# Dense stages in one f32 matmul instead of three f16 ones, and half of a search's counts on ScalarE

## The chip, the cores and the metric

The program runs on the eight cores of one Trainium2 chip. Each core has five engines with their own instruction streams: TensorE (PE; its weight loads are listed apart as PEld), VectorE (DVE), ScalarE (ACT), GpSimd (POOL) and SyncE (SP, which here only issues DMA). They meet through semaphores: an instruction waits until a counter has reached a value. TensorE writes to PSUM (eight banks), everything else lies in SBUF. The metric is the device time in microseconds of the slowest core.

## What is computed

Two layers, each an attention and a feed-forward block, with residual sums and layer norms in front of each block (x is 2 x 1024 tokens of 128 features; four cores share one batch entry). The parts that matter:

```python
# layer 0, feed-forward: 8 experts, top 2 of sigmoid gates (the kernel runs it twice, before and after attention 0)
h = gelu(einsum('nd,edf->enf', u, W1) + b1)            # 128 -> 512
outs = einsum('enf,efd->end', h, W2) + b2              # 512 -> 128
out = einsum('ne,end->nd', gates, outs)

# layer 1, feed-forward: expert 0 has the weights w, experts 1..7 all have pw(w)
a = abs(w); s = sort(a.ravel())
thr_bot, thr_top = s[k - 1], s[n - k]                  # k = n * 0.05
tier = where(a >= thr_top, -1.0, where(a <= thr_bot, 1.0, 0.0))
pw = w + 0.8 * w * tier
```

The attentions are causal softmax attentions with 16 heads (head size 8 in layer 0, 64 in layer 1).

## The kernel before

The order of the work on every core is: expert stage 0 (8 experts, 1024 tokens), attention 0, expert stage 1 (the same experts again), mixed stage 0 (the 2 distinct experts of layer 1), attention 1, mixed stage 1 (256 tokens of its own). Each engine's code is written out in that order; nothing is scheduled by a planner. Norms run on VectorE (`norm_vector`), the normalised tokens are transposed by TensorE and copied out of PSUM by ScalarE (`split_scalar`).

**Expert stages.** The work is cut into units: unit n = 4e + q is a quarter q of the 512 hidden features of expert e. `ffn_tensor` issues for each n: `hidden(n + 2)` (128 features x 1024 tokens, two moving tiles of 512 columns, into banks 0 to 3 by turns), every second unit one tiny matmul for the search, at some units a part of the bias, then `outputs(n)` (8 token tiles, 128 x 128 x 128 each, accumulated in banks 6 and 7 over an expert's four units). `ffn_scalar` does the gelu of unit n; `ffn_vector` adds an expert's result to x, weighted by the gate (`combine`).

A dense product is done by `three` (L274): both operands are held as a high and a low f16 part, and high x high, low x high and high x low are accumulated. So each operand has to be split. Tokens: uH (ScalarE) and uL (VectorE). Hidden values: ScalarE writes the gelu twice, in f32 (L517) and in f16 (L518), and the difference is made half on VectorE (L555, semaphore `split`), half on GpSimd (L431, `splitp`). Weights: GpSimd and, for the first expert, ScalarE and VectorE split them in stage 0; SyncE stores the halves in DRAM (`kept_halves`) and stage 1 loads them from there.

**The search.** The four thresholds of `pw` (bottom and top of two matrices) are found bit by bit: 32 rounds r, each counting how many of the 65,536 magnitudes lie below a candidate. In a round VectorE makes the candidates (`cand`), counts in four passes over 128 x 512 (L1125, with `accum_out`), TensorE adds the partitions with a ones matmul (L1163, 128 x 4, bank 5, semaphore `tot`), and VectorE compares and sets the bit (L1102, L1103). Rounds 0 to 14 ride in expert stage 0, 15 to 19 in attention 0, 20 to 31 in expert stage 1. At round 16 the keys change from the high to the low 16 bits (`low_keys`, L1109 and L1113).

**Attention 0** has 80 score units u (20 cells of 4 heads). In slot i TensorE does, in this order, `score(i + 4)`, some `maxima` (they have ended by slot 50), half of the `values` of the cell before, and at the slots of `TOTALS_AT` = {53, 60, 64, 68, 72} the ones matmul of a search round, at those of `PIECE_SLOTS` = {53, 61, 63, ...} transposes of a result (`tokens`), which VectorE divides (`divide`). Scores have two PSUM buffers: `score(u)` waits for the exp of u - 2 (L788). ScalarE only does the exps, one per unit (L924). VectorE runs a search round's compare and counts at the slots of `COUNTS_AT` = {51, 54, 61, 65, 69, 73}.

**After expert stage 1** GpSimd makes the changed weights from the thresholds in a chain of steps (`perturb_gpsimd`, 28 steps with the f16 splits), beside the norms of mixed stage 0 on VectorE; it starts when its last gelu split (L431) is done.

Of the kernel before, what the change touches and what calls it, by code (L numbers as in the profile page):

```python
# [25 lines left out]
P = 128  # L26
# [9 lines left out]
E0 = 8  # L36
# [71 lines left out]
def build(nc, a):  # L108
    with ExitStack() as ctx:
# [36 lines left out]
        gT = uT[0:E0, :]  # L146
# [8 lines left out]
        WSLOTS = 3  # L155
        wf = sb("wf", [P, 2, 2, DFF], F32)
        ws = sb("ws", [P, WSLOTS, 2, 2, DFF], F16)
        kept = nc.dram_tensor("kept_halves", (E0, P, 4 * DFF), F16, kind="Internal").ap()
        kept_sem = [sem(f"kept{j}") for j in range(WSLOTS)]
# [16 lines left out]
        cnt = sb("cnt", [P, NS], F32)  # L176
        below = sb("below", [P, NS], F32)
# [8 lines left out]
        m1H = sb("m1H", [P, E1, DFF], F16)  # L186
        m1L = sb("m1L", [P, E1, DFF], F16)
        m2H = sb("m2H", [P, E1, FC * D], F16)
        m2L = sb("m2L", [P, E1, FC * D], F16)
# [20 lines left out]
        def carve(spec):  # L210

            out, at = {}, 0
            for name, n, dt in spec:
# [8 lines left out]
        ff = carve([("h", HB * TOK, F32), ("hH", HB * TOK, F16), ("hL", HB * TOK, F16),  # L222
                    ("u2", TOK, F32), ("hT", TOK, F32), ("t0", DFF, F32), ("t1", DFF, F32), ("t2", DFF, F32)])
        u2 = ff.u2.rearrange("p (t d) -> p t d", t=T)
        fh, fhH, fhL = (v.rearrange("p (s n) -> p s n", s=HB) for v in (ff.h, ff.hH, ff.hL))
# [57 lines left out]
        def norm_call(norms, calls, fulls, tk=EVERY, more=0):  # L283

            return record(u=nsem.u, tr=nsem.tr, hi=nsem.hi, full=nsem.full, lo=nsem.lo, tk=tk,
                          u0=T * norms + more, c0=NCH * calls, f0=NCH * fulls)
# [53 lines left out]
        def split_scalar(act, n, full):  # L340

            for c in range(n.tk.chunks):
                s, w = n.tk.columns(c), n.tk.width
                act.wait_ge(n.tr, n.c0 + c + 1)
                if full:
                    nc.scalar.activation(uT[:, s], bank[c][:, 0:w], ACT.Copy).then_inc(n.full, 1)
                nc.scalar.activation(uH[:, s], bank[c][:, 0:w], ACT.Copy).then_inc(n.hi, 1)
# [11 lines left out]
        def ffn_sems(k):  # L359
            names = "h1 act split y x"  # L360
            bias = dict(gT=bsem.gT, gTs=bsem.gTs, b2=bsem.b2, xb=bsem.xb, c0=NCH * k)
            if k >= 2:
                return sems(f"f{k}", names, **bias)
            return sems(f"f{k}", names + " whi wfirst wsplit splitp",
                        wload=[sem(f"f{k}_wload{j}") for j in range(WSLOTS)], **bias)

        splits = sems("splits", "hi")
        POOL_HALF = EVERY.chunks - 1

        def split_units(e):  # L370
            return [(w, part) for w in range(2) for part in ("hi", "lo")]

        def load_expert(sp, f, e):

            if e >= 2:
                sp.wait_ge(*split_done(0, f, e - 2))
            sp.dma_start(wf[:, e % 2, :, :].rearrange("p w n -> p (w n)"), a["W"][e]).then_inc(f.wload[e % 2], 16)

        def keep_halves(sp, f, e):

            sp.wait_ge(*split_done(0, f, e))
            sp.dma_start(kept[e], ws[:, e % WSLOTS, :, :, :].rearrange("p w h n -> p (w h n)")
                         ).then_inc(kept_sem[e % WSLOTS], 16)

        def load_halves(sp, f, e):

            if e >= WSLOTS:
                sp.wait_ge(f.y, NCH * FC * (e - WSLOTS + 1))
            sp.dma_start(ws[:, e % WSLOTS, :, :, :].rearrange("p w h n -> p (w h n)"), kept[e]
                         ).then_inc(f.wload[e % WSLOTS], 16)  # L390

        def split_done(call, f, e):

            if call == 1:
                return f.wload[e % WSLOTS], 16 * (e // WSLOTS + 1)
            return (f.wfirst, 1) if e == 0 else (f.wsplit, e)

# [9 lines left out]
        def ffn_gpsimd(pool, call, f):  # L407
# [9 lines left out]
            def split_lo(e, w):  # L417
# [3 lines left out]
                if w == 1:  # L421
                    i.then_inc(f.wsplit, 1)
# [1674 lines left out]
```

## Time and profile before

| | |
|---|---|
| median of 3 runs | 650.85 us (646.55 to 658.7) |
| the profiled execution, its time | 645.81 us |
| its span on the slowest core (core 7) | 644.1 us |
| spans of the eight cores | 632.9 to 644.1 us |
| mean granted TensorE clock, core 7 | 0.879 of full |
| busy, share of the span | PE 77%, PEld 45%, DVE 78%, ACT 52%, POOL 37% |
| chain that ended last, by engine | DVE 41%, PE 41%, ACT 10%, issue 5% |

Expert stage 0 takes up roughly 14 to 141 us of the span, attention 0 to 339 us, expert stage 1 to 462 us, mixed stage 0 to 522 us, attention 1 to 620 us, mixed stage 1 the rest. A row of the timeline starts with the start and the duration in us; matmuls are pipelined, so their pace is read from the starts of neighbouring rows and not from their durations. An f32 matmul leaves two records (and two weight loads), which is why an x16 row of L606 is eight matmuls.

### The profile page before, as it was taken

To read this page: it belongs to the slowest core of one execution; us is meant where nothing else is said; L and a number is where in the kernel's file an instruction comes from. 1 tells how busy PE (TensorE), PEld (TensorE's weight loads), DVE (VectorE), ACT (ScalarE), POOL (GpSimd) and SP (SyncE) were. 2 spreads that over 40 slices of the span, in tenths; PEclk is the share of its full clock that TensorE was granted. 3 is DMA by queue.
4 is the path that set the end of the run, shared out by engine and by line. 5 is a ranking of instruction groups with operands and counts; after the bars stand their busy time and mean duration, and the time that the engine had idled before them with its cause. 6 is when DMAs were issued, how large, how long until landed. Compare 5 with 4: busy or idle time off the path is not lost.

```text
span 644.1 us, 11161 instructions; the slowest of 8 cores (632.9 to 644.1 us)
## 1 busy us (share of the span) xinstructions
PE 494.4 (77%) x4352; PEld 292.0 (45%) x4352; DVE 504.7 (78%) x1282; ACT 332.8 (52%) x398; POOL 241.1 (37%) x273
## 2 busy tenths in 40 slices
PE   3689888844598989998876889888437776879857
PEld 2356666531222333333334566665315542546745
DVE  6779988997597787878756899888995787678663
ACT  2636556621371645556543666566226603746825
POOL 3445757558000212223210444354692430727300
PEclk9989989995755999999796899999958898879996
DMA  6312220020300000000000011110003002122000
GB/s 169 131 38 95 68 66 34 34 99 0 83 16 1 1 2 1 2 2 1 1 2 0 1 66 35 34 35 1 9 1 91 1 1 60 40 50 52 2 2 8
DMA packets 12086, 21.44 MB, mean 33 GB/s; under 512 B 3321, under 2 KB 6274, under 8 KB 11906
## 3 DMA queue, kind: packets, MB, share of 16 engines
q1 hardware_dynamic: 12034, 20.73, 11.4%
q8 instruction: 34, 0.56, 0.4%
q14 instruction: 18, 0.15, 0.1%
HBM read 11.64 MB, written 4.33 MB: 25 GB/s over the span
## 4 chain that ended last, share of the span: by engine, by line
DVE 41%; PE 41%; ACT 10%; issue 5%; DMA 2%; SPq 0%; POOL 0%; DVEq 0%; ACTq 0%
DVE mx L999 7%; PE psum L277 6%; PE psum L278 6%; PE psum L279 6%; DVE x L540 6%; PE psum L839 5%; PE psum L819 5%; DVE arena L555 5%; DVE miss L1125 3%; DVE u L320 3%; ACT arena L517 3%; ACT arena L518 3%; PE psum L796 3%; DVE mx L1725 2%; ACT arena L924 2%
## 5 line engine op out<-in xcount | busy, mean ns | idle before, releaser
L431 POOL TENSOR_TENSOR arena<-arena 128x512 f16<-128x512 f32 x64 | 88.3, 1380 | 139.2 <-ACT arena L518 136.3
L517 ACT ACTIVATE arena<-psum,b 128x1024 f32<-128x1024 f32 (+1 forms) x80 | 84.1, 1051 | 96.4 <-PE psum L279 96.3
L999 DVE TENSOR_REDUCE mx<-psum 128x1 f32<-128x512 f32 (+1 forms) x192 | 96.7, 553 | 29.8 <-PE psum L823 25.5
L277 PE MATMUL psum<-ws,arena 128*128 128x128 f16 x512 | 91.2, 221 | 31.8 <-DVE x L540 20.7
L924 ACT ACTIVATE arena<-psum 128x1024 f32<-128x1024 f32 (+1 forms) x80 | 73.3, 939 | 63.0 <-PE psum L796 62.6
L555 DVE TENSOR_TENSOR arena<-arena 128x512 f16<-128x512 f32 (+2 forms) x80 | 73.4, 921 | 36.2 <-ACT arena L518 35.8
L279 PE MATMUL psum<-ws,arena 128*128 128x128 f16 x512 | 91.3, 221 | 0.0
L278 PE MATMUL psum<-ws,arena 128*128 128x128 f16 x512 | 91.2, 221 | 0.0
L518 ACT ACTIVATE arena<-psum,b 128x1024 f16<-128x1024 f32 (+1 forms) x80 | 83.6, 1045 | 0.0
L958 POOL TENSOR_SCALAR_AFFINE_SELECT arena<-arena 128x256 f32<-128x256 f32 (+1 forms) x80 | 29.8, 373 | 142.3 <-ACT arena L924 142.1
L819 PE MATMUL psum<-arena 96*128 96x512 f16 (+1 forms) x192 | 65.5, 389 | 16.3 <-ACT arena L940 6.6
L277 PEld LDWEIGHTS psum<-ws,arena 128*128 128x128 f16 x512 | 52.6, 103 | 44.6 <-issue 29.1
L277 PE MATMUL psum<-uH,ws 128*128 128x512 f16 x128 | 51.5, 402 | 1.1 <-ACT arena L518 1.1
L278 PEld LDWEIGHTS psum<-ws,arena 128*128 128x128 f16 x512 | 50.6, 99 | 1.9 <-issue 0.5
L278 PE MATMUL psum<-uH,ws 128*128 128x512 f16 x128 | 51.4, 401 | 0.0
L279 PE MATMUL psum<-uL,ws 128*128 128x512 f16 x128 | 51.2, 400 | 0.0
L279 PEld LDWEIGHTS psum<-ws,arena 128*128 128x128 f16 x512 | 50.6, 99 | 0.0
L335 PE MATMUL psum<-ident,u 128*128 128x128 f32 x42 | 14.2, 429 | 47.4 <-DVE u L320 47.1
L796 PE MATMUL psum<-arena 128*128 128x512 f16 (+3 forms) x192 | 46.0, 339 | 3.1 <-ACT arena L924 2.7
L819 PEld LDWEIGHTS psum<-arena 96*128 96x128 f16 x192 | 15.7, 100 | 67.5 <-DVE mx L999 57.1
L1125 DVE TENSOR_SCALAR_CACHE_REDUCE miss<-key_in,cand 128x512 uint16<-128x512 uint16 x64 | 44.8, 742 | 0.6
L540 DVE SCALAR_TENSOR_TENSOR x<-psum,gw,x 128x128 f32<-128x128 f32 x144 | 39.0, 342 | 2.9 <-PE psum L279 2.9
(302 smaller groups left out, 1142.2 us busy)
## 6 DMA issues: line engine op xcount, KB each, us to landing
wf<-in_W SPq DMA_DIRECT2D x8, 512.0 KB, 5.7
kept_halves<-ws SPq DMA_DIRECT2D x8, 512.0 KB, 2.9
ws<-kept_halves SPq DMA_DIRECT2D x8, 512.0 KB, 3.5
arena<-arena SPq DMA_DIRECT2D x24, 128.0 KB, 2.4
arena<-arena SPq DMA_DIRECT2D x24, 64.0 KB, 2.0
arena<-in_PJ SPq DMA_DIRECT2D x2, 512.0 KB, 5.7
x<-in_x SPq DMA_DIRECT2D x1, 512.0 KB, 3.8
arena<-mrow SPq DMA_DIRECT2D x20, 2.0 KB
```

The lines of the kernel that those rows point to most:

```text
L277: pe.matmul(out, lH, rH, start=start, stop=False, skip_group_check=skip)
L278: pe.matmul(out, lL, rH, start=False, stop=False, skip_group_check=skip)
L279: return pe.matmul(out, lH, rL, start=False, stop=stop, skip_group_check=skip)
L431: nc.gpsimd.tensor_tensor(fhL[:, n % HB, s], fh[:, n % HB, s], fhH[:, n % HB, s], ALU.subtract).then_inc(f.splitp, 1)
L517: nc.scalar.activation(dst, pre, func, bias=bias)
L518: nc.scalar.activation(dstH, pre, func, bias=bias).then_inc(f.act, 1)
L540: m = nc.vector.scalar_tensor_tensor(out=xs[:, tt, :], in0=out_bank(e, c, tk)[:, t * D:(t + 1) * D], scalar=gw[:, e, tt:tt + 1], in1=xs[:, ...
L555: nc.vector.tensor_tensor(fhL[:, n % HB, 0:half], fh[:, n % HB, 0:half], fhH[:, n % HB, 0:half], ALU.subtract).then_inc(f.split, 1)
L796: m = nc.tensor.matmul(scores[u_ % 2][:, c:c + w_], km0[:, HG * gi + j, kt * P:(kt + 1) * P], q0[:, gi, q:q + w_], start=True, stop=True)
L819: m = nc.tensor.matmul(o_, q0[0:TERMS, gi, t * P:(t + 1) * P], km0[0:TERMS, HG * gi + j, (t - i0 - nb + 1) * P:(t - i0 + 1) * P], start=Tr ...
L924: nc.scalar.activation(p0[:, s % 2, j, 0:WIDTH[w]], scores[u_ % 2][:, 0:WIDTH[w]], ACT.Exp, scale=float(DH0) ** -0.5).then_inc(n.exp, 1)
L999: m = nc.vector.reduce_max(mx0[:, j, t, s_:s_ + 1], b[:, c_:c_ + nb * P], AX_X)
```

## The change

1. The dense products of the two expert stages and the two mixed stages are one matmul with f32 operands. Tokens are kept as uT (f32) only, the gelu is written once (f32), expert weights are loaded as f32 into four slots in both stages; all splits, the kept halves in DRAM and the `split` semaphores go. Attentions still use `three`. The changed weights are made in f32 (24 steps), and GpSimd's only work in expert stage 1 is now that chain, with no gelu split ahead of it.
2. Of a round's four counts, the two of the second matrix (columns 1 and 3) go to ScalarE: a Sign activation with `accum_out`, with `edge` = candidate - 0.5 as its bias, so that the sum of the signs gives the count. TensorE's ones matmul waits for both engines; the ranks of those columns are rewritten to fit sums of signs. A new semaphore `cand` tells ScalarE that `edge` is there.
3. `combine` of expert e runs at VectorE's unit 4e + 4 instead of 4e + 5.

```diff
-                    m = three(pe, hidden_bank(n, tk)[:, c, :], (hH[:, w], hL[:, w]),
-                              (uH[:, tk.columns(c)], uL[:, tk.columns(c)]), True, True)
+                    m = nc.tensor.matmul(hidden_bank(n, tk)[:, c, :], wh[:, w], uT[:, tk.columns(c)],
+                                         start=True, stop=True)
...
-                        m = three(pe, b[:, t * D:(t + 1) * D],
-                                  (fhH[:, n % HB, r], fhL[:, n % HB, r]), (oH[:, w], oL[:, w]),
-                                  q == 0 and t == 0, q == FC - 1 and t == tk.per_chunk - 1, skip=True)
+                        m = nc.tensor.matmul(b[:, t * D:(t + 1) * D], fh[:, n % HB, r], wo[:, w],
+                                             start=q == 0 and t == 0, stop=q == FC - 1 and t == tk.per_chunk - 1,
+                                             skip_group_check=True)
...
-                nc.scalar.activation(dst, pre, func, bias=bias)
-                nc.scalar.activation(dstH, pre, func, bias=bias).then_inc(f.act, 1)
+                nc.scalar.activation(dst, pre, func, bias=bias).then_inc(f.act, 1)
                 if n < len(gate):
                     gate[n]()
                 weighted_bias(n)
+                if search is not None and n >= 3:
+                    search((n - 3) // 2, (n - 3) % 2)
...
-                dve.wait_ge(f.act, n + 1)
-                nc.vector.tensor_tensor(fhL[:, n % HB, 0:half], fh[:, n % HB, 0:half],
-                                        fhH[:, n % HB, 0:half], ALU.subtract).then_inc(f.split, 1)
...
                     nc.scalar.activation(p0[:, s % 2, j, 0:WIDTH[w]], scores[u_ % 2][:, 0:WIDTH[w]],
                                          ACT.Exp, scale=float(DH0) ** -0.5).then_inc(n.exp, 1)
+                    if u_ - 1 in COUNTS_AT:
+                        for part in range(2):
+                            search(COUNTS_AT[u_ - 1], part)
...
+        def search_scalar(act, rounds):
+
+            def slot(m, part):
+                r = rounds[0] + m
+                if r < rounds[1]:
+                    j = 2 * part + 1
+                    act.wait_ge(srch.cand, r + 1)
+                    nc.scalar.activation(miss[:, j, :].bitcast(F16), keys(r, j), ACT.Sign, scale=-1.0,
+                                         bias=edge[:, part:part + 1], accum_out=cnt[:, j:j + 1]).then_inc(srch.signs, 1)
+            return slot
...
+                    nc.vector.tensor_scalar(edge[:, :], against[:, 1::2], -0.5, None, ALU.add).then_inc(srch.cand, 1)
...
                     pe.wait_ge(srch.cnt, r + 1)
+                    pe.wait_ge(srch.signs, 2 * (r + 1))
                     nc.tensor.matmul(bank[5][:, 0:NS], ones[:, :], cnt[:, :], start=True, stop=True).then_inc(srch.tot, 1)
```

ScalarE in attention 0, slots 48 to 63, before; `t0_s` is the score's semaphore, and every row is exps:

```order
L924 ACTIVATE arena<-psum 128x1024 [waits t0_s] x3
L924 ACTIVATE arena<-psum 128x1024 [waits t0_s,t0_pv]
L924 ACTIVATE arena<-psum 128x1024 [waits t0_s] x3
L924 ACTIVATE arena<-psum 128x512 [waits t0_s,t0_pv]
L924 ACTIVATE arena<-psum 128x512 [waits t0_s] x3
```

The same place in the change; `srch_cand` is VectorE's word that `edge` is there, and L859 is the exp:

```order
L859 ACTIVATE arena<-psum 128x1024 [waits t0_s,t0_pv]
L1043 ACTIVATE miss,cnt<-m2a,edge 128x512 [waits srch_cand] x2
L859 ACTIVATE arena<-psum 128x1024 [waits t0_s] x3
L1043 ACTIVATE miss,cnt<-key_in,edge 128x512 [waits srch_cand] x2
L859 ACTIVATE arena<-psum 128x512 [waits t0_s,t0_pv]
L859 ACTIVATE arena<-psum 128x512 [waits t0_s] x3
```

After the exps of units 52, 55, 62, 66 and 70, ScalarE's stream now has two Sign passes that wait for VectorE, and the next exp stands behind them.

TensorE over one unit pair of expert stage 0 in the change; L402 is `hidden`, L421 `outputs`, L1119 the ones matmul:

```order
L402 MATMUL psum<-uT,ws 128x512 [waits f0_act]
L402 MATMUL psum<-uT,ws 128x512
L1119 MATMUL psum<-cnt,ones 128x4 [waits srch_signs,srch_cnt]
L421 MATMUL psum<-ws,arena 128x128 [waits f0_act]
L421 MATMUL psum<-ws,arena 128x128 x7
L402 MATMUL psum<-uT,ws 128x512 [waits f0_act,wload1]
L402 MATMUL psum<-uT,ws 128x512
L421 MATMUL psum<-ws,arena 128x128 [waits f0_act]
```

Where a unit had 6 matmuls of 512 columns and 24 of 128 with waits on `split` and `splitp`, it has 2 and 8, and waits for the gelu itself.

## Rows read from the trace of the kernel before

**Rows 1.** Groups by line: the gelu; last columns: busy us, mean ns, idle before.
```profile
L517 ACT ACTIVATE arena<-psum,b 128x1024 f32<-128x1024 f32 x72 | 80.3, 1116 | 94.6 <-PE psum L279 94.6
```

**Rows 2.** Windows: length, busy PE, PEld, DVE, ACT, POOL (instructions), clock, DMA share, GB/s.
```profile
344.00:352.00 8.00, 8.00 (x31) 5.72 (x31) 5.04 (x22) 3.83 (x8) 0.00 (x0) 0.50 0.00 0
378.00:384.00 6.00, 6.00 (x69) 4.48 (x67) 4.81 (x14) 4.84 (x6) 3.33 (x2) 1.00 0.00 0
...
309.00:313.00 4.00, 4.00 (x17) 1.65 (x18) 3.90 (x12) 1.02 (x1) 0.41 (x1) 0.50 0.02 4
```

**Rows 3.** Timeline of TensorE, first and last dense matmuls of both expert stages.
```profile
17.26 0.58 PE L277 MATMUL psum<-uH,ws 128*128 128x512 f16 x1
138.85 0.22 PE L279 MATMUL psum<-ws,arena 128*128 128x128 f16 x1
349.17 0.59 PE L277 MATMUL psum<-uH,ws 128*128 128x512 f16 x1
460.05 0.22 PE L279 MATMUL psum<-ws,arena 128*128 128x128 f16 x1
```

**Rows 4.** Timeline of TensorE at full clock inside a unit: pace of f16 matmuls.
```profile
94.97 0.38 PE L279 MATMUL psum<-uL,ws 128*128 128x512 f16 x1
95.19 0.22 PE L277 MATMUL psum<-ws,arena 128*128 128x128 f16 x1
95.25 0.22 PE L278 MATMUL psum<-ws,arena 128*128 128x128 f16 x1
```

**Rows 5.** Timeline of TensorE, f32 matmuls: eight of 128 columns; four of 512, side by side.
```profile
513.17 2.05 PE L606 MATMUL psum<-b,uT 2*128 2x128 f32 x16
515.15 0.23 PE L277 MATMUL psum<-m2H,arena 128*128 128x128 f16 x1
...
303.33 1.07 PE L839 MATMUL psum<-arena 128*32 128x512 f32 x8
```

**Rows 6.** Groups by line, ScalarE: a 128 x 512 pass with a bias operand.
```profile
L1592 ACT ACTIVATE arena<-psum,bqs 128x512 f16<-128x512 f32 x4 | 2.7, 687 | 3.0 <-PE psum L279 2.9
```

**Rows 7.** Timeline of ScalarE, attention 0: the exp of unit 53.
```profile
293.59 1.02 ACT L924 ACTIVATE arena<-psum 128x1024 f32<-128x1024 f32 x1 [0.22 <-PE psum L796]
```

**Rows 8.** Timeline of VectorE, attention 0: last maximum, round 15 taken, candidate of round 16.
```profile
295.51 0.28 DVE L990 TENSOR_SCALAR mrow<-psum 32x128 f16<-32x128 f32 x1 [0.70 <-PE psum L808]
...
301.24 0.15 DVE L1099 TENSOR_TENSOR rank<-rank,psum 128x4 f32<-128x4 f32 x1
...
305.88 0.17 DVE L1122 TENSOR_SCALAR cand<-low 128x4 f32<-128x4 f32 x1
```

**Rows 9.** Timeline of TensorE, attention 0: scores (L796) and search totals (L1163), slots 51 to 61.
```profile
296.41 1.00 PE L796 MATMUL psum<-arena 128*128 128x512 f16 x4
...
299.82 0.38 PE L1163 MATMUL psum<-cnt,ones 128*128 128x4 f32 x2
...
300.54 0.38 PE L796 MATMUL psum<-arena 128*128 128x512 f16 x1
...
...
308.98 0.56 PE L1163 MATMUL psum<-cnt,ones 128*128 128x4 f32 x2 [2.32 <-DVE miss L1125]
309.40 1.01 PE L796 MATMUL psum<-arena 128*128 128x512 f16 x3
```

**Rows 10.** Timeline of GpSimd: the last step of the weight chain.
```profile
483.05 1.16 POOL L1230 TENSOR_TENSOR m2L<-arena,m2H 128x512 f16<-128x512 f32 x1
```

**Rows 11.** Timeline of VectorE: norm of mixed stage 0, a gelu split, norm of attention 1.
```profile
467.18 7.03 DVE L320 TENSOR_SCALAR u<-x,mv,nrm 128x128 f32<-128x128 f32 x8
...
499.79 7.78 DVE L555 TENSOR_TENSOR arena<-arena 128x1024 f16<-128x1024 f32 x2 [0.71 <-ACT arena L518]
...
525.48 3.51 DVE L320 TENSOR_SCALAR u<-x,mv,nrm 128x128 f32<-128x128 f32 x8
```

**Rows 12.** Timeline of TensorE, mixed stage 1: two `hidden` starts in sequence.
```profile
637.20 0.42 PE L277 MATMUL psum<-uH,m1H 128*128 128x256 f16 x1
...
638.48 0.42 PE L277 MATMUL psum<-uH,m1H 128*128 128x256 f16 x1
```

More of the change, by code:

```diff
@@ L151, in build @@
         b2_1 = sb("b2_1", [E1, D], F32)
[L155 to L159, printed above, removed]
+        WSLOTS = 4
+        ws = sb("ws", [P, WSLOTS, 2, DFF], F32)
         NS = 4
@@ L176, in build @@
         cnt = sb("cnt", [P, NS], F32)
+        edge = sb("edge", [P, 2], F32)
         below = sb("below", [P, NS], F32)
@@ L281, in build, with norm_call @@
         nsem = sems("norm", "u tr hi full lo")
-        def norm_call(norms, calls, fulls, tk=EVERY, more=0):
+        def norm_call(norms, trs, halves, fulls, tk=EVERY, more=0):
             return record(u=nsem.u, tr=nsem.tr, hi=nsem.hi, full=nsem.full, lo=nsem.lo, tk=tk,
-                          u0=T * norms + more, c0=NCH * calls, f0=NCH * fulls)
+                          u0=T * norms + more, t0=NCH * trs, c0=NCH * halves, f0=NCH * fulls)
         def norm_early(dve, n, src, *seen):
@@ L359, in ffn_sems @@
         def ffn_sems(k):
-            names = "h1 act split y x"
+            names = "h1 act y x"
             bias = dict(gT=bsem.gT, gTs=bsem.gTs, b2=bsem.b2, xb=bsem.xb, c0=NCH * k)
[L362 to L390, printed above, removed]
@@ new lines, in ffn_sems, with load_expert, loaded @@
+            return sems(f"f{k}", names, **bias)
+        wload = [sem(f"wload{j}") for j in range(WSLOTS)]
+        def load_expert(sp, call, fs, e):
+            k = E0 * call + e
+            if k >= WSLOTS:
+                c_, e_ = divmod(k - WSLOTS, E0)
+                sp.wait_ge(fs[c_].y, NCH * FC * (e_ + 1))
+            sp.dma_start(ws[:, e % WSLOTS, :, :].rearrange("p w n -> p (w n)"), a["W"][e]).then_inc(wload[e % WSLOTS], 16)
+        def loaded(call, e):
+            return wload[e % WSLOTS], 16 * (E0 // WSLOTS * call + e // WSLOTS + 1)
@@ L454, in hidden @@
                 e, q = divmod(n, FC)
-                (hH, hL), _ = weights(e)
+                wh, _ = weights(e)
                 if ne == E0 and q == 0:
@@ L470, in outputs @@
                 e, q = divmod(n, FC)
-                _, (oH, oL) = weights(e)
+                _, wo = weights(e)
                 if ne == E1 and n == FC:
@@ L1060, in attn0_vector @@
             add()
-        srch = sems("srch", "cnt tot done few")
+        srch = sems("srch", "cand cnt signs tot done few")
         HIGH_BITS, LOW_BITS = 15, 16
@@ L1961, in _ @@
                 transpose_tensor(pe, m.n, u)
-                pe.wait_ge(m.n.lo, m.n.c0 + m.n.tk.chunks)
-                pe.wait_ge(ptb.lo, 2)
+                pe.wait_ge(m.n.full, m.n.f0 + m.n.tk.chunks)
+                pe.wait_ge(load.mix, 16 * 4)
                 ffn_tensor(pe, m.f, E1, m.n.tk, mix_weights, bias_tensor(pe, m.f, m.g, E1, m.n.tk, b2_1),
```

157 lines of the change are left out of this document (47 added, 110 removed).

## The prediction

> **What bounds the kernel now.** I read the page first: PE and DVE share the chain that ended last about evenly, so no engine bounds the whole and each stage is to be read by itself. Then the timeline of PE, stage by stage. In expert stage 1 the first dense matmul starts at 349.17 and the last at 460.05, 110.9 us for 32 units, 3.47 us each; in stage 0 it is 17.26 to 139.07, 121.8 us, 3.81 us each [rows 3]. Inside a unit f16 matmuls follow at one per 0.215 us with 512 columns and one per 0.055 us with 128 [rows 4], so a unit's own PE work is 6 x 0.215 + 24 x 0.055 = 2.61 us: in both stages PE waits about a quarter to a third of the time, for the gelu splits on VectorE and GpSimd and for VectorE's counts queued around them. The windows show a granted clock of 1.00 (2.4 GHz) in the dense part and 0.50 (1.2 GHz) at a stage's beginning, after PE has had little to do [rows 2].
>
> **The f32 matmul.** What counts is a unit's PE work after the change: 2 matmuls of 512 columns and 8 of 128. Eight f32 matmuls of 128 columns take 515.15 - 513.17 = 1.98 us, 0.248 each [rows 5]; they have few rows but load all 128 weight columns, so I take them as they are. That is 4.5 times the f16 pace, against 3 for `three`. For 512 columns with full weights there is no row. Lower bound: four times 0.215, 0.86. Upper bound: four narrow ones side by side take at most 1.07 together [rows 5]. I take 0.87, near the lower, because the extra over a factor 4 in the 128-column case (0.03 per matmul) looks like a fixed cost per matmul that long columns hide. A unit is then 2 x 0.87 + 1.98 = 3.72 us, between 2 x 0.86 + 8 x 0.215 = 3.44 (128 columns at exactly four f16 passes: 0.215) and 2 x 1.07 + 1.98 = 4.12.
>
> **Who waits in an expert stage then.** ScalarE has one gelu, 1.12 us [rows 1], and one Sign pass per unit; a 128 x 512 pass with a bias operand takes 0.69 us [rows 6]. That is 1.8 us in 3.7. VectorE got through its work in 3.5 us a unit and loses half of its counts and all gelu splits. So PE bounds the stage. The new wait of the ones matmul on ScalarE: the two Sign passes follow the gelus of units 2m+3 and 2m+4, and the total is asked for only after `hidden(2m+5)`; when a combine holds the candidates up by 2 us, the gelu behind the Sign is late by 1 us and its `outputs` are still a unit and a half away. I cost it at nothing; it begins to cost when ScalarE needs over about 3.5 us per unit.
> PE work per stage: 32 x 3.72 = 119.0; the ones matmuls, two short records each as the f32 ones above, 0.25 x 15 = 3.8 or x 12 = 3.0; the bias's eight f32 products and eight transposes about 3.0; the beginning at half clock costs half of 2.8 us, 1.4 [rows 2, 3]. Stage 0: 127.2 against 121.8, **+5.4**. Stage 1: 126.4 against 110.9, **+15.5**. Between the bounds of the unit the two together are +3 to +46.
> What falls away: the weight splits on GpSimd, the store and load of halves, one gelu write, all under PE's time in the new balance, so nothing more. Weight loads are as large as before (512 KB each) and come up to four experts ahead.
>
> **A rule that speaks against the change's clock.** In the densest stretches of before, PE busy all of 6 us, the granted clock is 1.00 [rows 2], and all eight cores are in that stage together; I take full clock for the sum. The Trainium skill (TensorE: Matmul & The Clock Gate, section "Seeing it yourself") says that once three cores of a die run dense matmuls a current limit takes the die's clock to 13/16. By the row the two stages cost +21 us, by the rule 56 us more; it is a rival below.
>
> **Attention 0.** Here the change puts a wait in ScalarE's stream, and what is queued behind it is the next exp, for which `score` two units on waits.
> Round 15: VectorE is free at 295.79 [rows 8], so `edge` is there at about 296.1. ScalarE, which did exp 53 at 293.59 [rows 7], now waits until then, does two Sign passes (1.4) and exp 53 until 298.5; score 55 started at 296.41 [rows 9]: +2.1.
> Round 16: the total of round 15 is at 299.82 [rows 9], about 302.1 now. VectorE takes it after a divide at 303.5 (301.24 before [rows 8]), does one step more, `low_keys` and the candidate, which took from 301.24 to 305.88 + 0.17 [rows 8], and `edge`: 308.8. Two Sign passes to 310.2, exp 56 to 310.8. Score 58, at 300.54 before [rows 9], waits for exp 56: **+10.3**. From there to the next total lie 6.1 us of work (300.54 to 308.98 less the wait of 2.32), so it comes at 316.9, where it was at 308.98 because it waited 2.32 us for VectorE's four counts [rows 9]. That wait is now covered: net +7.9 at this point.
> Rounds 17, 18, 19: total seen after 0.3, four short steps 0.8, two Sign passes 1.4, exp 1.0: the next score comes 3.5 us after the total and came 0.42 after it (308.98 to 309.40 [rows 9]). 3 x 3.1 = +9.3. The buffers are two deep, so nothing of this is won back.
> Clock: after the one 2.3 us wait of before, the clock stands at 0.50 from 309 to 313 [rows 2], 4 us of PE work at half pace, 2 us lost. After the change there are four waits longer than that. If each leaves the same, 4 x 2 less the 2 of before: +6.
> Attention 0: 7.9 + 9.3 + 6 = **+23.2**. Bounds: with half the Sign price and no more cold stretches than before, +12; with the clock down from the first of these waits to the end of the stage, +35.
>
> **Mixed stages.** The GpSimd chain runs until 484.2 [rows 10], and beside it VectorE's eight L320 take 7.03 us, where they take 3.51 alone [rows 11]. The chain loses four steps (3.9 us with gaps) and starts as soon as VectorE's last small counts are done, about 3 us earlier relative to the stage's end. I give the norms 2.5 us less and the two uL splits with their wait 1.9: -4.4. In the units, two L555 took 7.78 us [rows 11] where others take 1.2 each, about 5.5 us of stall that goes, and 8 units cost 1.1 us more each: -5.5 + 9, of which I take 1 off for the other splits. Mixed stage 0: **-2**.
> Mixed stage 1 is at half clock, a unit is 638.48 - 637.20 = 1.28 us [rows 12], all PE. At half clock its matmul of 256 columns goes from 0.64 to 0.88 and two of 128 from 0.64 to 1.0: +0.6 x 8 = 4.8, less about 2.3 for splits out of the chain: **+2.5**.
>
> **Sum.** 5.4 + 15.5 + 23.2 - 2 + 2.5 = +44.6 on the profiled run's 645.8 us (span 644.1): 690.4. The median shown is 5 us above that execution; I take 690.
>
> **Rivals.**
> *The clock is limited.* PE is busy without a break for 2 x 125 us on eight cores. If the granted clock then stands near 0.81, as the page of the Trainium skill would have it, 250 us of work takes 58 more: about 748. For it: the PE duty rises from about three quarters to nearly all. Against it: 6 us fully busy at 1.00 [rows 2] within a stage of such stretches. 10%.
> *The f32 matmul is cheaper with full rows* (this one ends on the other side). If the 0.248 comes from the narrow operand and a full f32 matmul needs only two f16 passes, a unit is 1.9 us of PE, ScalarE's 1.8 and the waits between the engines decide, and it comes out near 2.4: 64 units at 2.4 are 154 us against 232.7, -79, and with attention +23 about 590. It decides below about 3.0 us a unit. The narrow f32 row of 512 columns, at 1.07, speaks against it. 5%.
> *The waits in attention 0 are hidden and the unit is at its lower bound.* Then +3 in the expert stages and almost nothing in attention: 646 to 655, no change. For it: ScalarE is idle nearly half of attention 0. Against it: the exp stands behind the wait in one stream, and two buffers cannot bridge 8 us. 7%.
> *The Sign passes cost far more,* by an accumulator read or a function table change. They cost nothing in the expert stages up to 2 us each, and 10 more passes x 1.3 us in attention: about 705 to 720. The order of the change shows no table load beside them. 8%.
>
> **How the numbers follow.** The forecast case has 70%. Its own bounds are 645.8 + 3 + 12 = 661 and 645.8 + 46 + 35 = 727, but both ends need all the bounds together; 668 to 715 holds nearly all of it. With the dear Sign passes: 668 to 722 for 8 in 10. A measurement of this kernel can tell about 2% from no change, so slower begins at 664: forecast case, limited clock and dear passes, 88%; same 7%; faster 5%.
>
> **What would show it.** Right: in both expert stages PE is busy over 95% with no idle of note, units follow at 3.7 us, f32 matmuls of 512 columns start 0.87 apart and of 128 columns 0.25 apart; in attention 0 the scores after slots 53, 60, 64, 68 wait for an exp, about 8, 3, 3, 3 us, and the exp for VectorE's `edge`; the clock falls behind these waits. Wrong: a unit below 3.4 or above 4.1; Sign passes far from 0.7; PE waiting for signs in the expert stages; a granted clock between the two levels throughout a stage; attention 0 as long as before.

## The result and the profile after

The changed kernel takes 667.8 us (median of 4 runs, 665.7 to 670.8) against 649.4 for the kernel before (4 runs, 646.6 to 658.7). The ratio is 1.030, 95% interval [1.021, 1.039]: slower, by about 18 us. The forecast was 690 us with a range from 668 to 722; the time lies 0.2 us below the range, and the loss is less than half of the forecast one. Some executions of one kernel show a lower granted clock on four cores and run longer (five of experiment 1, 681 to 715 us, four of experiment 6, 670 to 711, one of experiment 9, 636); the times and ratios given below leave them out, and they have no trace.

The page of the changed kernel: span and the shares of the engines, two of the rows in 40 slices, and the shares of the chain that ended last; then PE's row of the kernel before.

```profile
span 665.3 us, 9425 instructions; the slowest of 8 cores (659.3 to 665.3 us)
...
PE 549.0 (83%) x3608; PEld 337.3 (51%) x3608; DVE 365.4 (55%) x1099; ACT 299.8 (45%) x441; POOL 116.4 (17%) x173
...
PE   1999999955688989884664999999956997769877
...
PEclk9999999986556999995789699999995998798897
...
PE 67%; DVE 22%; ACT 5%; issue 3%; DMA 2%; SPq 0%; POOL 0%; DVEq 0%; ACTq 0%
```
```profile
PE   3689888844598989998876889888437776879857
```

PE is now busy through both expert stages, slices 2 to 8 and 23 to 29, at a granted clock of 0.9 and more except in slice 23, the beginning of stage 1. The weak places are slices 9 to 11 and, deeper than before, slices 19 to 22: the end of attention 0.

A table by stage says more than the page. A stage here runs from VectorE's first normalised tile (L316, before L320) to that of the next stage; each number is the median over the eight cores of the profiled run, in us, and the forecast is beside it.

| stage | before | after | difference | forecast |
|---|---|---|---|---|
| expert 0 | 139.9 | 138.6 | -1.3 | +5.4 |
| attention 0 | 193.3 | 213.2 | +19.9 | +23.2 |
| expert 1 | 123.3 | 135.5 | +12.2 | +15.5 |
| mixed 0 | 53.1 | 50.8 | -2.3 | -2 |
| attention 1 | 94.0 | 93.5 | -0.5 | 0 |
| mixed 1 | 20.2 | 18.4 | -1.8 | +2.5 |

The differences add up to 26, and the median span of a core grew by 24.5 (637.2 to 661.7). The time of a kernel is that of its slowest core, and that span grew by 21.2 only (644.1 to 665.3). Core 7, on which I had built the forecast, was the slowest before, because its mixed stage 0 took 58.3 and its attention 1 97.9, 9 us more than the median core. In the profiled run after the change no core has such a surplus: in mixed stage 0 all eight lie between 50.5 and 51.0.

**The dense units.** Timeline of PE, core 7, after: the first rows of the dense part of expert stages 0 and 1 with the last of each, and between them the last units of stage 1 (start, duration, engine, line, tiles, form, number of records; an f32 matmul leaves two records).

```profile
20.17 2.05 PE L402 MATMUL psum<-uT,ws 128*128 128x512 f32 x2
...
138.64 2.03 PE L421 MATMUL psum<-ws,arena 128*128 128x128 f32 x16
...
370.39 5.93 PE L402 MATMUL psum<-uT,ws 128*128 128x512 f32 x8
...
478.37 1.95 PE L421 MATMUL psum<-ws,arena 128*128 128x128 f32 x16
480.16 1.88 PE L402 MATMUL psum<-uT,ws 128*128 128x512 f32 x4
481.88 1.95 PE L421 MATMUL psum<-ws,arena 128*128 128x128 f32 x16
483.66 1.88 PE L402 MATMUL psum<-uT,ws 128*128 128x512 f32 x4
...
485.82 5.08 PE L421 MATMUL psum<-ws,arena 128*128 128x128 f32 x44
```

From 478.37 to 481.88 is one unit: 3.51 us, without a gap. Its two matmuls of 512 columns take 481.88 - 480.16 = 1.72, 0.86 each; its eight of 128 columns take 480.16 - 478.37 = 1.79, 0.223 each. The forecast had 0.87 and 0.248. The dense part of stage 0 runs from 20.17 to about 140.5, 120.3 us against 121.8 before [rows 3], that of stage 1 from 370.39 to 490.90, 120.5 against 110.9.

Where PE waited, by engine and line waited for (in total us, times, longest), kernel before and then after, core 7:

```profile
PE psum L277 <- DVE x L540: 23.9, 29, 3.3
PE psum L277 <- DVE arena L555: 11.2, 5, 6.4
...
PE psum L1163 <- DVE miss L1125: 5.2, 5, 2.3
```
```profile
PE psum L331 <- DVE u L316: 46.4, 8, 13.5
PE psum L731 <- ACT arena L859: 22.1, 12, 7.6
```

The waits of the f16 units for VectorE's combines (L540) and splits (L555) are gone, and inside the expert stages (25 to 138 us and 375 to 490) PE has no wait at all. In attention 0 there are now 22.1 us of waits of the scores (L731) for the exp (L859). The 46.4 us of L331 lie outside the dense units: they are the transposes at the beginning of the stages, waiting for the norm.

**Attention 0.** Timeline of PE and then of ScalarE and VectorE around rounds 15 to 17, core 7, after; in brackets the idle time ahead of the row and what ended it. They answer to [rows 7 to 9].

```profile
297.37 0.61 PE L731 MATMUL psum<-arena 128*128 128x512 f16 x3 [1.91 <-ACT arena L859]
...
301.84 0.59 PE L1119 MATMUL psum<-cnt,ones 128*128 128x4 f32 x2
...
311.01 0.61 PE L731 MATMUL psum<-arena 128*128 128x512 f16 x1 [7.63 <-ACT arena L859]
...
319.21 0.34 PE L1119 MATMUL psum<-cnt,ones 128*128 128x4 f32 x2
...
322.87 0.61 PE L731 MATMUL psum<-arena 128*128 128x512 f16 x3 [3.32 <-ACT arena L859]
```
```profile
308.96 0.72 ACT L1043 ACTIVATE miss<-key_in,edge 128x512 f16<-128x512 uint16 x1 [9.82 <-DVE edge L1078]
309.58 0.19 ACT L1043 ACTIVATION_READ_ACCUMULATOR miss<-key_in,edge 128x1 f32 x1
309.68 0.70 ACT L1043 ACTIVATE miss<-key_in,edge 128x512 f16<-128x512 uint16 x1
310.29 0.18 ACT L1043 ACTIVATION_READ_ACCUMULATOR miss<-key_in,edge 128x1 f32 x1
310.38 1.06 ACT L859 ACTIVATE arena<-psum 128x512 f32<-128x512 f32 x2
```
```profile
303.92 0.15 DVE L1052 TENSOR_TENSOR rank<-rank,psum 128x4 f32<-128x4 f32 x1
...
308.75 0.17 DVE L1078 TENSOR_SCALAR edge<-cand 128x2 f32<-128x2 f32 x1
```

Read from the bottom: VectorE takes the total of round 15 at 303.92, writes `edge` at 308.75, ScalarE has stood still for 9.82 us and does two Sign passes from 308.96, then the exp at 310.38, and the score follows at 311.01, 7.63 us late. The next total, of round 16, is at 319.21, and the score behind it waits 3.32 us, until 322.87, because the Sign passes of round 17 stand ahead of its exp. Two more waits of 3.32 follow in the same way behind the totals of rounds 17 and 18 (scores at 332.92 and 342.49).

### The profile page after: what moved, and what is told of

Same layout as the page of the kernel before. It is cut to its first block, busy times and chain, and to the rows that moved or that the text cites. A ratio compares the mean times of both kernels' runs of the same rounds, so it can differ in the third digit from the quotient of the medians.

```text
span 665.3 us, 9425 instructions; the slowest of 8 cores (659.3 to 665.3 us)
## 1 busy us (share of the span) xinstructions
PE 549.0 (83%) x3608; PEld 337.3 (51%) x3608; DVE 365.4 (55%) x1099; ACT 299.8 (45%) x441; POOL 116.4 (17%) x173
## 4 chain that ended last, share of the span: by engine, by line
PE 67%; DVE 22%; ACT 5%; issue 3%; DMA 2%; SPq 0%; POOL 0%; DVEq 0%; ACTq 0%
PE psum L402 20%; PE psum L421 19%; DVE mx L938 7%; PE psum L774 6%; PE psum L754 5%; PE psum L731 3%; ACT arena L859 2%; DVE mx L1662 2%; DVE u L316 1%; DVE bn L296 1%; DMA x<-in_x 1%; PE psum L541 1%; PE psum L586 1%; PE psum L273 1%; DVE x L479 1%
## 5 line engine op out<-in xcount | busy, mean ns | idle before, releaser
L421 PEld LDWEIGHTS psum<-ws,arena 128*128 128x128 f32 x1024 | 121.5, 192 | 14.9 <-issue 14.3
L421 PE MATMUL psum<-ws,arena 128*128 128x128 f32 x1024 | 126.5, 277 | 0.0
L402 PE MATMUL psum<-uT,ws 128*128 128x512 f32 x256 | 125.5, 617 | 0.0
L859 ACT ACTIVATE arena<-psum 128x1024 f32<-128x1024 f32 (+1 forms) x80 | 73.2, 935 | 59.5 <-PE psum L731 58.8
L731 PE MATMUL psum<-arena 128*128 128x512 f16 (+3 forms) x192 | 47.1, 345 | 22.0 <-ACT arena L859 22.0
L402 PEld LDWEIGHTS psum<-uT,ws 128*128 128x128 f32 x256 | 46.3, 200 | 35.9 <-issue 35.9
L331 PE MATMUL psum<-ident,u 128*128 128x128 f32 x42 | 12.2, 429 | 46.2 <-DVE u L316 46.1
L774 PE MATMUL psum<-arena 128*32 128x512 f32 (+3 forms) x384 | 42.6, 541 | 2.2 <-POOL arena L897 2.0
L731 PEld LDWEIGHTS psum<-arena 128*128 128x128 f16 x192 | 16.6, 100 | 46.6 <-ACT arena L859 33.4
L1043 ACT ACTIVATE miss<-key_in,edge 128x512 f16<-128x512 uint16 x32 | 22.8, 713 | 33.8 <-DVE edge L1078 33.8
L1043 ACT ACTIVATE miss<-m2a,edge 128x512 f16<-128x512 uint16 x32 | 22.8, 713 | 23.3 <-DVE edge L1078 23.3
L331 PEld LDWEIGHTS psum<-ident,u 128*128 128x128 f32 x42 | 7.0, 177 | 50.8 <-DVE u L316 35.7
L758 PE MATMUL psum<-maskb,identb 128*128 128x128 bf16 x128 | 32.0, 250 | 0.0
L1568 ACT ACTIVATE arena<-psum 128x512 f32<-128x512 f32 x36 | 21.7, 602 | 22.0 <-PE psum L1387 21.8
L1662 DVE TENSOR_REDUCE mx<-psum 128x1 f32<-128x512 f32 (+3 forms) x48 | 23.6, 547 | 3.7 <-PE psum L1359 3.7
```

What stands on the lines that cost most here:

```text
L402: m = nc.tensor.matmul(hidden_bank(n, tk)[:, c, :], wh[:, w], uT[:, tk.columns(c)], start=True, stop=True)
L421: m = nc.tensor.matmul(b[:, t * D:(t + 1) * D], fh[:, n % HB, r], wo[:, w], start=q == 0 and t == 0, stop=q == FC - 1 and t == tk.per_chun ...
L731: m = nc.tensor.matmul(scores[u_ % 2][:, c:c + w_], km0[:, HG * gi + j, kt * P:(kt + 1) * P], q0[:, gi, q:q + w_], start=True, stop=True)
L758: m = nc.tensor.matmul(o_[:, (nb - 1) * P:nb * P], identb[:, :], maskb[:, :], start=False, stop=True)
L774: m = nc.tensor.matmul(bank[6 + qc][32 * j:32 * j + 32, q:q + w_], v0[:, kt, HG * (gi) + j, :], p0[:, s % 2, j, c:c + w_], start=kt == 0, ...
L859: nc.scalar.activation(p0[:, s % 2, j, 0:WIDTH[w]], scores[u_ % 2][:, 0:WIDTH[w]], ACT.Exp, scale=float(DH0) ** -0.5).then_inc(n.exp, 1)
```

## The experiments

All differences are by stage, medians over the eight cores as in the table above.

**1. The counts of attention 0 back to VectorE.** In the changed kernel, rounds 15 to 19 count all four columns on VectorE; an odd column's count is turned into the scale of the signs.

```diff
+        def on_vector(r):
+            return 15 <= r < 20
-                if r < rounds[1]:
+                if r < rounds[1] and not on_vector(r):
```

> The changed kernel, except that in rounds 15 to 19 (attention 0) VectorE counts all four columns again and no Sign pass stands in ScalarE's stream there. Theory W (the 20 us that attention 0 gained are the waits of exp, and so of score, behind the Sign passes and VectorE's edge, 7.6 + 3 x 3.3 + 1.9 us on core 7, and their cold stretches): attention 0 goes back from 208.9 to about 190 us, the four waits of L731 for ScalarE are gone, the whole is about 648 us (645 to 652), level with the kernel before. Rival C (the 20 us come from something else that the f32 change did to this stage, such as a lower clock on entry): attention 0 stays over 203 us and the whole over 662.

Measured: 647.1 us (6 runs), ratio to the kernel before 1.002 [0.998, 1.007]. Attention 0 takes 191.7, 21.5 us less than in the changed kernel; every other stage is within 0.9 of it. Theory W holds: the loss in attention 0 comes with the Sign passes there, and without them the time of the slowest core is level with the kernel before. The median core is not level: its span is 641.9, against 637.2 before.

**2. All counts back** (`on_vector` is always true): the f32 matmuls, without any Sign pass. The earlier `combine`, part 3 of the change, is still in it; no run takes that one apart.

> The changed kernel with all counts on VectorE, so the f32 matmuls alone. Theory P (PE bounds the expert stages, and the Signs there are worth nothing): same as the run with counts back in attention only, 646 to 652 us, dense units at 3.50 us. Rival V (the f32 stages stay at 3.5 us a unit only because VectorE lost half of its counts): units become 3.7 us or more, and the whole is 6 to 14 us above that run, 654 to 662.

Measured: 649.6 us (10 runs), ratio 1.005 [1.001, 1.008]. The expert stages take 141.0 and 136.3, against 139.2 and 136.3 with the Sign passes (experiment 1). Theory P holds: in the f32 kernel the Sign passes are worth 2 us in stage 0 and nothing in stage 1, since PE bounds both. The ratio near 1 hides a loss: on the median core the span is 644.6 against 637.2, 7.4 us more, of which expert stage 1 alone is 13.0 (136.3 for 123.3). It is the kernel before whose slowest core lies 7 us above its median one.

**3. Sign passes in the f16 kernel, expert stages only.** The kernel before with `edge`, the Sign passes, the doubled ranks and `on_vector` as in experiment 1.

> The kernel before, f16 throughout, with the Sign passes of the odd columns on ScalarE in the two expert stages only. Theory V (in the f16 kernel a unit waits for VectorE, 3.47 us in stage 1): two counts fewer per two units, about 0.3 to 0.5 us less a unit in stage 1, 10 to 15 us less there; in stage 0, where GpSimd also splits the weights, 0 to 5 less; 632 to 642 us against 649. Rival G (the units wait for GpSimd or for ScalarE, which now has two gelus and a Sign pass, 3.1 us): no change, or some us slower, 648 to 656.

Measured: 635.9 us (4 runs), ratio 0.985 [0.978, 0.993]. The saving is where I had not put it: 7.0 us in stage 0 (139.9 to 132.9) and 1.9 in stage 1 (123.3 to 121.4), for 0 to 5 and 10 to 15 expected. Mixed stage 0, which the edit does not touch, is 5.3 us longer (53.1 to 58.4), so the median core's span fell by 5.1 only (637.2 to 632.1); why is open, but the granted clock in that stage was lower, 0.72 to 0.82 by core against 0.80 on five cores before. PE's waits for VectorE in this run, core 7, against 23.9 and 11.2 before:

```profile
PE psum L278 <- DVE arena L560: 10.9, 5, 6.2
...
PE psum L278 <- DVE x L545: 8.1, 21, 1.9
PE psum L1200 <- ACT miss L1119: 7.3, 16, 0.9
```

The waits for the combines (`x`) fell by 15.8 us, and 7.3 us of new waits for the Sign passes took half of that back: this half of the change does pay in the kernel whose units wait for VectorE, by 1.5% with an interval clear of no change.

**4. Sign passes in the f16 kernel, everywhere.**

> The kernel before (f16 throughout) with the Sign passes of the odd columns on ScalarE in all three stages, attention 0 too. With the same passes in the expert stages only it took 635.9 us, attention 0 193.9 us. Theory W (the waits of exp behind the Sign passes are a matter of the order in ScalarE's stream and have nothing to do with f32): attention 0 takes 211 to 215 us, the whole 653 to 658, slower than before although the expert stages gain. Rival (the waits need the f32 stages, such as their load of the engines at the stage's start): attention 0 stays at 193 to 197 and the whole at 634 to 640.

Measured: 657.8 us (one run), attention 0 214.8, 20.9 more than with the passes in the expert stages only. The waits are the same as in the changed kernel, to 0.01 us:

```profile
289.64 0.61 PE L801 MATMUL psum<-arena 128*128 128x512 f16 x3 [1.91 <-ACT arena L929]
...
303.06 0.61 PE L801 MATMUL psum<-arena 128*128 128x512 f16 x1 [7.62 <-ACT arena L929]
...
313.70 1.03 PE L801 MATMUL psum<-arena 128*128 128x512 f16 x3 [3.32 <-ACT arena L929]
...
324.93 0.61 PE L801 MATMUL psum<-arena 128*128 128x512 f16 x3 [3.31 <-ACT arena L929]
...
332.92 0.70 PE L801 MATMUL psum<-arena 128*128 128x512 f16 x3 [3.32 <-ACT arena L929]
```

They sum to 19.5 us and have nothing to do with f32.

**5. The Sign passes of attention 0 put later** in ScalarE's stream, in the changed kernel.

```diff
-                    if u_ - 1 in COUNTS_AT:
-                            search(COUNTS_AT[u_ - 1], part)
+                    if u_ in SIGNS_AT:
+                            search(SIGNS_AT[u_], part)
+        SIGNS_AT = {55: 0, 60: 1, 65: 2, 69: 3, 73: 4}
```

> The changed kernel with the Sign passes of rounds 15 to 19 behind exp 55, 60, 65, 69 and 73 instead of 52, 55, 62, 66 and 70, as late as their total allows. Theory W: the candidates are there before ScalarE comes to them, exp never waits for VectorE, the waits of L731 over 3 us vanish, attention 0 is 188 to 195 us and the whole 645 to 652. Rival R (what counts is the ring of total, candidate, count, and the time of the Sign pass itself, not its place in the stream): the wait moves to the ones matmul (L1119) and the whole stays at 660 or more.

Measured: 647.0 us (8 runs), ratio to the kernel before 1.002 [0.997, 1.007]; attention 0 193.5. The waits of 3.3 us are gone and the long one is 4.10 at 308.39; the time is as with VectorE's counts. So it is the place of the pass in the stream that cost 20 us, not the pass; Rival R is ruled out.

**6. PE kept at work through three of the waits.**

```diff
+                        pe.wait_ge(n.z, FILL[HG * s + j])
+                        for _ in range(10):
+                            nc.tensor.matmul(bank[4], identb[:, :],
+                                             identb[:, :].unsqueeze(1).to_broadcast([P, TPC, P]), start=True, stop=True)
```

> The changed kernel with ten matmuls of 512 columns (bf16, result unused, bank 4) ahead of the scores that follow slots 61, 65 and 69 of attention 0, so that PE works through its three waits of 3.3 us; the first, long wait stays as it is. Theory K (my forecast: the clock that each wait leaves at 0.5 to 0.6 costs some 2 us a wait, 6 in all): the granted clock behind the three waits is 1.00, attention 0 takes 208 to 210 us instead of 213 to 214. Rival L (behind a wait PE is not short of work, since the next wait is for VectorE and ScalarE again, so the clock costs next to nothing): attention 0 stays at 212 to 215, although the clock is higher. If the ten matmuls outlast their wait, up to 1.5 us more each.

The ten matmuls stand ahead of the scores that follow slots 61, 65 and 69. Measured: 662.9 us (one run), attention 0 209.8 against 213.2. Windows of core 7, first of the changed kernel and then of this one (from:to, length, busy time and number of records of PE, PEld, DVE, ACT, POOL, granted clock, DMA share, GB/s):

```profile
314.00:318.00 4.00, 4.00 (x16) 0.65 (x14) 0.81 (x2) 2.48 (x4) 0.88 (x3) 0.64 0.00 0
322.00:326.00 4.00, 3.13 (x16) 1.30 (x17) 0.00 (x0) 2.64 (x3) 1.11 (x3) 0.72 0.00 0
334.00:338.00 4.00, 4.00 (x26) 0.99 (x19) 0.00 (x0) 1.47 (x2) 0.65 (x2) 0.58 0.01 4
```
```profile
314.00:318.00 4.00, 3.40 (x18) 1.45 (x17) 2.78 (x9) 2.15 (x5) 0.58 (x2) 1.00 0.00 0
322.00:326.00 4.00, 3.88 (x29) 1.88 (x27) 2.00 (x9) 1.42 (x2) 0.41 (x1) 1.00 0.02 4
334.00:338.00 4.00, 3.14 (x25) 0.99 (x23) 0.88 (x4) 3.84 (x7) 0.90 (x3) 1.00 0.00 0
```

With PE busy through a wait the granted clock behind it is 1.00 instead of 0.58 to 0.72, and the stage is 3.4 us shorter, 1.1 us for each wait. The ten matmuls take 2.33 us and fit into waits of 3.3. Theory K holds in kind, and its price of 2 us a wait was nearly twice too high.

**7. The bias product over 128 rows** instead of 8 and 2.

```diff
-                                         gT[0:ne, tt * P:(tt + 1) * P], b2[0:ne, :],
+                                         gT[:, tt * P:(tt + 1) * P], b2[:, :],
```

> The changed kernel, with the operands of the bias product (gT and the second biases) widened from 8 or 2 rows to 128 rows, the rest zero; the result is the same. My price of 0.248 us for an f32 matmul of 128 columns was read from this product with 8 rows; in the changed kernel the same product with 2 rows takes 0.246 us each while the full matmuls of L421 take 0.223. Theory N (few rows cost time): sixteen products of L541 take 0.223 each, 3.57 us for 16, like L421. Rival S (their price comes from something else, such as one start and stop for each product, or a fixed cost per matmul of this place): still 0.245 to 0.25 each. The whole is 665 to 670 either way.

The bias product of mixed stage 0, first in the changed kernel, then here:

```profile
537.43 2.05 PE L541 MATMUL psum<-b,gT 2*128 2x128 f32 x16
539.40 5.62 PE L421 MATMUL psum<-m2p,arena 128*128 128x128 f32 x48
```
```profile
538.10 1.95 PE L541 MATMUL psum<-b,gT 128*128 128x128 f32 x16
539.88 5.52 PE L421 MATMUL psum<-m2p,arena 128*128 128x128 f32 x48
```

Eight products take 1.97 us with 2 rows and 1.78 with 128: 0.246 and 0.223 each. Theory N holds: here an f32 matmul with few rows is 10% dearer than one with all of them. The same comes out in the expert stages, where four products with 8 rows took 1.08 us (67.50 to 68.58, changed kernel) and with 128 rows 0.98 (68.32 to 69.30): 0.025 less each. The row from which I took the price was of the dear kind. It had 2 rows (`2*128` in [rows 5]), not 8 as the expectation above says, so like is compared with like: 0.248 and 0.246. The whole took 670.5 us (one run).

**8. GpSimd's chain longer by ten passes**, results unused.

```diff
+            for r in range(LATE_STEPS if first == 0 and past else 0):
+                nc.gpsimd.tensor_tensor(ff.t0, m1f[:, :], m1a[:, :], ALU.mult).then_inc(late, 1)
```

> The changed kernel with ten passes of GpSimd over 128 x 512 f32 (results unused) ahead of its chain of weight changes, 13 us, so that the chain ends some 21 us into the mixed stage 0 instead of 8, later than in the kernel before (17). Theory G (the mixed stage gained because GpSimd's chain is out of VectorE's way and the weights of its second expert are there in time): the norm's eight products (L316) take 5 to 7 us instead of 2.6, the second expert waits for its weights, and mixed stage 0 takes 56 to 62 us instead of 51. Rival H (it gained because the splits are gone, whatever GpSimd does): it stays at 51 to 53.

Measured: 672.2 us (one run); mixed stage 0 takes 54.7, 3.9 more, with cores between 52.7 and 58.3, the spread that the kernel before has too (52.9 to 58.3). The stage lies between the ranges of both theories. What Theory G says of the norms is seen, but on the second one, of `u2`, which runs beside the chain and takes 6.64 us (2.38 in the changed kernel); the first stayed at 2.17. PE has no wait for the second expert's weights on cores 4 and 7, so that part of G did not happen.

```profile
500.35 2.17 DVE L316 TENSOR_SCALAR u<-x,mv,nrm 128x128 f32<-128x128 f32 x8
...
507.22 6.64 DVE L316 TENSOR_SCALAR arena<-u,mv,nrm 128x128 f32<-128x128 f32 x8
```

The gain from the shorter chain is thus shown in kind only, not how much of the 2.3 us it makes. Cores 4 and 7 did the same work, and yet their stages differ by 3.5 us. The windows behind it, core 4 and then core 7:

```profile
515.00:520.00 5.00, 5.00 (x21) 3.13 (x20) 0.00 (x0) 2.35 (x3) 4.76 (x4) 0.65 0.00 0
520.00:525.00 5.00, 5.00 (x25) 3.27 (x25) 2.08 (x9) 3.19 (x4) 3.13 (x4) 1.00 0.10 26
```
```profile
515.00:520.00 5.00, 5.00 (x16) 3.42 (x15) 0.00 (x0) 2.35 (x3) 4.76 (x4) 0.50 0.00 0
520.00:525.00 5.00, 5.00 (x12) 2.93 (x13) 1.82 (x9) 2.13 (x4) 2.83 (x4) 0.50 0.08 26
```

Both cores enter with PE cold; on core 7 the clock stays at 0.50 for nearly 7 us longer. At half pace that is about 3.4 us, an estimate from these windows, and accounts for the 3.5. The kernel before shows the same on its cores 2 and 6: a mean granted clock in mixed stage 0 of 0.73 and 57.7 us, against 0.80 and 53 us on cores 0, 1, 3, 4 and 5. Its core 7 (58.3 us at 0.79) does not fit, so the clock is not the whole of its surplus.

**9. A version that takes what pays:** f16 halves and Sign passes in the expert stages, VectorE's counts in attention 0 (experiment 3), and f32 by f32 in the two mixed stages.

> The run with f16 halves and Sign passes in the expert stages only (635.9 us), and in addition f32 by f32 in the two mixed stages: their weight halves, u halves and gelu halves fall away. If what the f32 matmul saves is the splits around it, and that pays where a stage is short of VectorE and GpSimd and not of PE, mixed stage 0 goes from 59.6 to 51 to 54 us and mixed stage 1 stays within 1 us: 627 to 633 us. Rival (PE's dearer matmuls cancel it): 634 to 638.

Measured: 633.3 us (5 runs), ratio to the kernel before 0.982 [0.976, 0.988]. Mixed stage 0 takes 55.3, not the 51 to 54 expected, against 58.4 in experiment 3 and 53.1 in the kernel before; mixed stage 1 takes 18.9 against 20.2. The median core's span is 4.1 us shorter than in experiment 3 (632.1 to 628.0), as much as these stages gained; as a whole the two can't be told apart (their intervals overlap).

**10. Each Sign pass of the expert stages three times over**, in the changed kernel.

```diff
+                    for _ in range(0 if 15 <= r < 20 else EXTRA):
+                        nc.scalar.activation(miss[:, j, :].bitcast(F16), keys(r, j), ACT.Sign, scale=-1.0,
+                                             bias=edge[:, part:part + 1], accum_out=cnt[:, j:j + 1]).then_inc(again, 1)
```

> The changed kernel with every Sign pass of the two expert stages done three times over (the extra results are overwritten by the same ones; attention 0 as in the changed kernel). ScalarE then needs about 1.05 + 3 x 0.9 = 3.8 us a unit against PE's 3.50. Theory P (PE alone bounds the stages and ScalarE has about 1.5 us a unit to spare): the units come out at ScalarE's pace, near 3.8 us, and each stage is 8 to 12 us longer, the whole 684 to 692. Rival Q (the candidates come to ScalarE late, so that each pass more also delays the gelu behind it before ScalarE is full): units of 4.2 us or more, the whole over 710. If the queue absorbs it, under 675.

Measured: 739.6 us (one run); expert stage 0 took 176.2 (+37.6) and stage 1 164.3 (+28.8), 2.5 and 2.4 us for each of their 15 and 12 rounds, or about 1.0 a unit. Rival Q holds. (Beside the passes, the edit makes each pass wait for the one before it.) ScalarE isn't full: three passes start 0.85 us apart, 3 x 0.85 + 1.05 = 3.6 us a unit. It waits, and PE with it. A row of ScalarE's timeline, and one of the waits by engine and line, core 7:

```profile
84.48 0.72 ACT L1046 ACTIVATE miss<-m2a,edge 128x512 f16<-128x512 uint16 x1 [4.46 <-DVE edge L1085]
```
```profile
PE psum L1126 <- ACT miss L1050: 42.4, 27, 2.9
```

I read these waits as a ring: total on PE, candidate and `edge` on VectorE, Sign passes on ScalarE, total. The waits of the total for the Sign passes sum to 42.4 us in 27 rounds on core 7, of the 66.4 that the two stages grew by. Between 60 and 160 us the granted clock was 0.91, so part of the rest is clock; no run takes the two apart.

## Why the prediction was wrong, step by step

- **PE bounds the expert stages after the change:** right. PE has no wait in their units, and experiment 2 shows the Sign passes to be worth next to nothing there.
- **The unit, 3.72 us: the step that failed.** It measures 3.51. The 512-column term was right (0.86 measured, 0.87 taken). The 128-column term was 0.248 and is 0.223: "they have few rows but load all 128 weight columns, so I take them as they are". Experiment 7 shows that the few rows, 2 in that row, are what costs. 8 x 0.025 + 2 x 0.01 is 0.22 a unit, 7 us a stage, 14 in all. The lower bound, 0.215, was nearer to the truth, and I explained its distance from my row as a fixed cost of each matmul.
- **The ones matmul, 0.25:** 0.14 measured, from 471.14 to 471.28 in the row below; 27 of them, 3 us less. The dense parts of the two stages came out 13 us shorter than forecast (120.3 for 127.2, 120.5 for 126.4), not 17, so the bias product and the cold beginning took about 4 more than costed; I did not take them apart.

```profile
471.14 0.28 PE L1119 MATMUL psum<-cnt,ones 128*128 128x4 f32 x2
471.28 2.03 PE L421 MATMUL psum<-ws,arena 128*128 128x128 f32 x16
```

- **The Sign passes cost nothing in the expert stages:** right at their real size, two in 1.42 us with the reads of their sums (308.96 to 310.38) where I had 1.4. "It begins to cost when ScalarE needs over about 3.5 us per unit" was wrong in kind: at 3.6 us by sum the stages lost 1.0 us a unit and not 0.1, with PE waiting for the Sign passes (experiment 10).
- **Attention 0, waits:** right in place, cause and size. Forecast +10.3 for the first two together with 2.3 of it covered, then 3 x 3.1, which is 17.2; measured waits 1.91, 7.63 and 3 x 3.32, 19.5 us, or 17.2 less the same 2.3. With 3.4 for the clock this is 20.6 for a stage that grew by 19.9.
- **Attention 0, clock, +6:** too high. Experiment 6 gives 1.1 us for each of three waits; the long one was not tested. I priced four cold stretches of 4 us each at half pace. Over the 4 us behind the waits the clock was 0.64, 0.72 and 0.58 and not 0.50, which by itself brings 2 us down to 1.1 to 1.7. The stage is +19.9 for a forecast of +23.2.
- **The limited clock** (rival, after the Trainium skill, TensorE: Matmul & The Clock Gate, section "Seeing it yourself", which would take the clock to 13/16): the trace of the changed kernel does not agree. In the windows from 60 to 130 us and from 400 to 485 us PE was busy without a break and the granted clock was 1.00, on each of the eight cores; the unit of 3.51 us holds to the last one. Here the measurement decides.
- **Mixed stage 0, -2:** the median core agrees (-2.3), but that is in part luck. The norm of u took 2.55 us for 7.03 on core 7, 4.5 less where I gave 2.5, and the granted clock over the stage, of which my sum has no term, rose from about 0.80 to between 0.85 and 0.89. The stall and the dearer units were not tested apart. On core 7 the stage was 7.4 us shorter.
- **Attention 1 and the base: the second failed step.** I costed nothing there and made the sum on the slowest core's time. That core had 9 us more than the median core in mixed stage 0 and attention 1, and in the profiled run of the changed kernel there are no such cores. The slowest core gained 5 us less than the sum of the stages says. What makes cores differ in this way is shown for one case only, experiment 8: the same work, with the clock at 0.50 for longer. The surplus is not gone for good, either: in experiment 10, built on the changed kernel, cores 2 and 3 have it again, with 55.5 against 51 us in mixed stage 0 and 98.5 against 93.5 in attention 1.
- **Mixed stage 1, +2.5:** wrong in sign, -1.8 on the median core. It wasn't tested apart; experiment 9 against experiment 3 gives -1.3 for f32 there.

Put together: stages forecast at +44.6, measured +26.2; 10 us of the difference is in the expert stages, 3.3 in attention 0, 4.3 in mixed stage 1. From +26 it is +21 on the slowest core, and +18 between the medians of the runs: the base.

## What to carry to other kernels

Take a price from a row with the same shape of both operands, rows included: a matmul that looked alike but had 2 of 128 rows was 11% off, and a term that counts 512 times leaves no room for that. Before moving a count or a reduction to an engine that "is idle half the time", look at what stands behind it in that engine's stream: placed three to five exps later the same Sign passes cost next to nothing, and placed where they were, 20 us. Make the sum stage by stage on the median core, and treat what the slowest core has above it as a term of its own, which can come and go from one variant to the next.

## What the runs showed of the chip

- An f32 matmul of 128 x 128 by 512 columns takes 0.86 us, four times the f16 one of 0.215 [rows 4]; of 128 columns 0.223, about four times 0.055; with 2 rows 0.246, and 0.248 in the row from which I priced it, which has 2 rows too. The Trainium skill (FP8 and Floating Point Precision, section "TensorE Precision Notes") counts four passes through the array for true f32; the trace agrees, with 0.86 / 0.215 = 4.0. Against three f16 passes and their splits the f32 form, by experiment 2, is level in the time of the slowest core (1.005 [1.001, 1.008]) and 7.4 us dearer on the median core: it loses 13.0 us in expert stage 1 and wins 1.0 and 1.9 in the mixed stages.
- A Sign pass over 128 x 512 with a sum, and the read of that sum (0.19 us), overlap: one pass follows another after 0.72 us (308.96 to 309.68), and after 0.85 where it waits for the one before it (84.48 to 85.33 in experiment 10).
- Keeping PE at work through a 3.3 us wait with matmuls of no use took the clock behind it from 0.58 to 0.72 up to 1.00 and gave back 1.1 us a wait, net of what the matmuls took (experiment 6, one run).
